# Three re-orderings in a chunked recurrent layer: aggregated statistics, an earlier row transpose, a later residual add

## The diff under test

In emit_pro, ten small VectorE operations that combine the four bn_stats results become one bn_aggr. In emit_mid, the row transposes augT and r1T with their copies (augrow on ScalarE, r1aug on VectorE) and the broadcast rep1 are recorded ahead of the 32 block transposes, not behind them. The four adds that write s leave emit_mid2 for a new function emit_slast, which the loop calls behind emit_big_evacs of the first half.

```diff
@@ emit_pro
-            a1 = V([bn[3], bn[0], bn[1], bn[2]], lambda e: e.reduce_sum(st[:, 0:1], tb[:, 1:24:3], axis=AX))
...
-            b5 = V([b4, b3], lambda e: e.tensor_tensor(st[:, 4:5], st[:, 4:5], st[:, 3:4], OP.subtract))
-            c1_ = V([b5], lambda e: e.tensor_single_scalar(nw[:, 0:1], st[:, 4:5], EPS, OP.add))
+            ag = V([bn[0], bn[1], bn[2], bn[3]], lambda e: e.bn_aggr(st[:, 0:2], tb[:]))
+            c1_ = V([ag], lambda e: e.tensor_single_scalar(nw[:, 0:1], st[:, 1:2], EPS, OP.add))
             c2_ = V([c1_], lambda e: e.reciprocal(st[:, 5:6], nw[:, 0:1]))
-            c3_ = V([c2_], lambda e: e.tensor_tensor(st[:, 6:7], st[:, 4:5], st[:, 5:6], OP.mult))
+            c3_ = V([c2_], lambda e: e.tensor_tensor(st[:, 6:7], st[:, 1:2], st[:, 5:6], OP.mult))
@@ emit_mid, ahead of the transposes (the same lines are removed behind them)
+            rc["augT"] = T([rc["inv0"], dep_prow, dep_prow2, L["eyef"]],
+                           lambda e: e.transpose(prow[:], st[:, 11:12], eyef[:]), inc=True)
+            dep_aug_free = R[c - 2].get("bigb") if c >= 2 else None
+            rc["auge"] = S([rc["augT"], dep_aug_free],
+                           lambda e: e.activation(augrow[c % 2][:], prow[:], AF.Identity, bias=0.0, scale=1.0))
+            rc["r1T"] = T([nwd, rc["auge"], L["eyef"]],
+                          lambda e: e.transpose(prow[:], st[:, 8:9], eyef[:]), inc=True)
+            rc["r1a"] = V([rc["r1T"], c_r1a], lambda e: e.tensor_copy(r1aug[0:1, :], prow[:]))
...
+            rc["rep1"] = T([rc["r1a"], c_o32, dep_prep],
+                           lambda e: e.matmul(prep1[:], ones32row[:], r1aug[0:1, :], start=True, stop=True, skip_group_check=True), inc=True)
@@ emit_mid2 / emit_slast
                 rc[f"wup{q}"] = wu
+            return
+
+        def emit_slast(c):
+            rc = R[c]
             sb_ = s_t[c % 2]
+            wdst = [pb4, pff[0], pff[1], pff[2]]
...
             for q in range(NQ):
                 slast = V([rc[f"wup{q}"], dep_s_free, slast], lambda e, q=q: e.tensor_tensor(
                     sb_[:, 512 * q:512 * (q + 1)], x2_t[:, 512 * q:512 * (q + 1)], wdst[q][:], OP.add))
             rc["s1"] = slast
-            return
@@ the loop
                 emit_mid2(c)
                 emit_big_evacs(c, 0)
+                emit_slast(c)
                 emit_big_half(c, 1)
```

More of the change, by code:

```diff
@@ L503, in emit_mid @@
             nwd = rc["st0"]
+            dep_prow = R[c - 1].get("rm2e") if c >= 1 else None
+            dep_prow2 = R[c - 1].get("s1") if c >= 1 else None
+            rc["augT"] = T([rc["inv0"], dep_prow, dep_prow2, L["eyef"]],
[6 more added lines that the diff above has]
+            rc["r1a"] = V([rc["r1T"], c_r1a], lambda e: e.tensor_copy(r1aug[0:1, :], prow[:]))
+            if TRUNC == 221:
+                rc["last"] = [rc["r1a"], rc["auge"]]
+                return
+            dep_prep = R[c - 1].get("hf1") if c >= 1 else None
+            rc["rep1"] = T([rc["r1a"], c_o32, dep_prep],
+                           lambda e: e.matmul(prep1[:], ones32row[:], r1aug[0:1, :], start=True, stop=True, skip_group_check=True), inc=True)
+            if TRUNC == 222:
+                rc["rep1e"] = V([rc["rep1"]], lambda e: e.tensor_copy(u_sb[0:8, :], prep1[0:8, :]))
+                rc["last"] = [rc["rep1e"]]
+                return
             tb2 = [pb2, pb4]
@@ L839, in build_nc @@
                         emit_mid2(c)
+                        if "last" not in R[c]:
+                            emit_slast(c)
                 if TRUNC == 3:
```

## The computation

```python
xn = _layernorm(x)                        # (16, 2048, 2048), f32
# s: recurrent block on xn
xh = layernorm(xn, gamma, beta)
u  = einsum('bsd,dr->bsr', xh, W_in) + b_in            # r = 8
h  = scan(h[t] = sigmoid(decay_logit) * h[t-1] + u[t])
x2 = xn + einsum('bsr,rd->bsd', h, W_out) + b_out + xh * D_skip
hf = relu(einsum('bsd,dr->bsr', layernorm(x2, gamma, beta), W_down) + b_down)   # r = 32
s  = x2 + einsum('bsr,rd->bsd', hf, W_up) + b_up
# g: 8-bit fake-quantized 2048 x 2048 layer on xn
y  = relu(einsum('bsd,df->bsf', fake_quant(xn), fake_quant(kernel)) + fake_quant(bias))
g  = silu(fake_quant(y))
return x + s * g
```

## The kernel as it stood

| | |
|---|---|
| time, median of 2 runs | 2380.14 us (2362.9 to 2397.38) |
| profiled execution | 2357.13 us, span of its slowest core 2355.6 us |
| busy PE / DVE / ACT / POOL | 58% / 50% / 31% / 13% of the span |
| chain that ended last, by engine | DVE 37%, PE 27%, issue 16%, ACT 12%, POOL 3% |
| granted TensorE clock, mean of a core | 0.724 to 0.725 on all 8 cores |

### Profiler output for the unedited kernel

One profiled execution on the slowest core, in us unless ns is written; L12 is line 12 of the kernel. 1 busy time (PEld: TensorE's weight loads), 2 busy tenths in 40 slices (PEclk: granted clock), 3 DMA queues, 4 the chain that ended last, 5 costly groups with the idle time before them and its releaser, 6 DMA issues.

```text
span 2355.6 us, 27628 instructions; the slowest of 8 cores (2353.2 to 2355.6 us)
## 1 busy us (share of the span) xinstructions
PE 1360.3 (58%) x5025; PEld 578.7 (25%) x5025; DVE 1185.4 (50%) x3143; ACT 732.3 (31%) x772; POOL 298.7 (13%) x132
## 2 busy tenths in 40 slices
PE   1343343366666666666666666666666666666664
PEld 0222222222222222222222222222222222222221
DVE  4333333345555555555555555555555555555552
ACT  0211212123333333333333333333333333333332
POOL 0000000001111111111111111111111111111111
PEclk9999999996666666666666666666666666666666
DMA  1112121101111111111111111111111111111110
GB/s 23 46 40 50 36 53 37 54 1 37 36 36 37 36 36 36 37 36 36 36 36 36 37 36 37 36 36 37 36 37 37 37 36 38 43 37 37 36 37 27
DMA packets 56496, 86.51 MB, mean 37 GB/s; under 512 B 11118, under 2 KB 44014, under 8 KB 52206
## 3 DMA queue, kind: packets, MB, share of 16 engines
q1 hardware_dynamic: 56348, 84.75, 14.7%
HBM read 51.17 MB, written 33.55 MB: 36 GB/s over the span
## 4 chain that ended last, share of the span: by engine, by line
DVE 37%; PE 27%; issue 16%; ACT 12%; POOL 3%; DVEq 2%; SPq 1%; ACTq 0%; DMA 0%; POOLq 0%
PE py L710 12%; DVE x2tmp L616 4%; DVE x L617 4%; POOL s L797 3%; PE pb L410 3%; DVE t L450 3%; PE pb L376 3%; DVE st L484 3%; PE pb L578 3%; DVE s L687 3%; ACT xn L478 3%; DVEq L73 2%; DVE t L727 2%; DVE u_sb L586 2%; ACT g L792 2%
## 5 line engine op out<-in xcount | busy, mean ns | idle before, releaser
L710 PE MATMUL py<-kq,ixqT 128*128 128x512 bf16 x2048 | 592.1, 461 | 163.1 <-DVE t L730 131.8
L797 POOL TENSOR_TENSOR s<-g,s 128x1024 f32<-128x1024 f32 x64 | 150.1, 2346 | 2035.7 <-ACT g L792 1987.8
L710 PEld LDWEIGHTS py<-kq,ixqT 128*128 128x128 bf16 x2048 | 234.3, 114 | 526.3 <-issue 377.6
L641 ACT ACTIVATE sqscr<-x 128x512 f32<-128x512 f32 x128 | 80.6, 630 | 413.8 <-DVE x L617 411.4
L466 ACT ACTIVATE st<-nw 128x2 f32<-128x2 f32 x32 | 6.6, 206 | 613.6 <-DVE nw L465 613.5
L522 PE MATMUL pb<-eyeb,xnb 128*128 128x128 bf16 x512 | 118.6, 244 | 127.9 <-DVE xnT L526 86.9
L801 POOL TENSOR_TENSOR o<-s,x 128x1024 f32<-128x1024 f32 x64 | 149.7, 2340 | 17.5 <-POOL s L797 17.5
L539 PE MATMUL pb<-eyeb,qbf 128*128 128x128 bf16 x512 | 125.8, 265 | 12.1 <-ACT qbf L494 1.4
L413 DVE CAST kq<-pb 128x512 bf16<-128x512 f32 x64 | 44.3, 692 | 161.0 <-PE pb L410 161.0
L543 DVE CAST ixqT<-pb 128x512 bf16<-128x512 f32 x128 | 88.6, 692 | 49.5 <-PE pb L539 49.5
L484 DVE TENSOR_REDUCE st<-xn 128x1 f32<-128x2048 f32 x32 | 73.1, 2286 | 77.0 <-ACT xn L478 77.0
(11 more groups left out here) (183 smaller groups left out, 1901.1 us busy)
## 6 DMA issues: line engine op xcount, KB each, us to landing
x<-L_attn_x SPq DMA_DIRECT2D x32, 1024.0 KB, 8.4
out<-o SPq DMA_DIRECT2D x64, 512.0 KB, 3.4
xn<-L_ffn_kernel SPq DMA_DIRECT2D x128, 64.0 KB, 2.4
s<-L_ffn_kernel SPq DMA_DIRECT2D x128, 64.0 KB, 2.3
wint<-L_attn_W_in SPq DMA_DIRECT2D x16, 4.0 KB
wdnt<-L_attn_W_down SPq DMA_DIRECT2D x16, 16.0 KB
x<-L_attn_W_up SPq DMA_DIRECT2D x1, 256.0 KB
eyef<-c_eye_f SPq DMA_DIRECT2D x1, 64.0 KB
```

What stands on the lines that cost most here:

```text
L641: sq.append(S(deps, lambda e, q=q: e.activation(sqscr[:], x2_t[:, 512 * q:512 * (q + 1)], AF.Square, bias=0.0, scale=1.0, accum_out=st[:, ...
L710: mmlast = T(deps, lambda e, j=j, qq=qq, fofs=fofs, ixb=ixb: e.matmul(py[qq][:], ixb[:, 128 * j:128 * (j + 1)], kq[:, D * j + fofs:D * j + ...
L797: sg = G([e4, rc["s1"], rc.get("tap_s")], lambda e, h=h: e.tensor_tensor(sb_[:, 1024 * h:1024 * (h + 1)], g_t[:], sb_[:, 1024 * h:1024 * ( ...
```

## Measured

The edit cost 8.6% of the run time.

The changed kernel takes 2564.07 us (median of 9 runs, 2563.19 to 2570.39) against 2362.98 us (median of 8 runs): slower, ratio 1.0858, 95% interval 1.084 to 1.0877. That is 201 us, or 6.5 us for each of the 31 steps from chunk to chunk. The profiled execution took 2567.2 us. Single runs are longer when the cores of one die show a lower granted clock (one of 13 further runs of the kernel before took 2387.9 us, with 0.706 on that die and 0.725 on the other), and the median of the kernel before is 2380.14 us over its first two runs, 2362.98 us over eight and 2357.17 us over the 13 of the experiments.

What follows compares the result with a forecast made beforehand. The prediction took a chain across the engines, with no engine filled, to set the pace. 8.1 + 0.4 - 1.4 = 7.1 us a chunk, times 31 = 220 us on 2357 us: about 2580 us, 2540 to 2625.

Steps and rivals of the forecast that it cites:

- The path: On TensorE, r1T waits for augrow, written behind ScalarE's SiLU work, and all 32 transposes wait behind r1T.
- 8.1 us for the transposes: TensorE's 32 transposes move from beside the SiLU work to behind it, costing 8.1 us a chunk.
- 0.4 us for a hand-over: Between rep1 and L578, the hand-over to and from VectorE costs some 0.4 us a chunk.
- 1.4 us back from the statistics: One bn_aggr replaces ten small operations between L451 and L461; everything that follows comes about 1.4 us earlier.
- nothing for the later adds: Second half of L710 starts about 3.5 us sooner, but TensorE then blocks at r1T: idle time moved, no gain.
- The reason given: For the later adds: VectorE has the same work ahead of the next chunk's statistics, so the 3.5 us gains nothing.
- The other side: augrow done before ScalarE's SiLU work, TensorE never blocks, L578 5.6 us a chunk earlier: about 2185 us; faster by over 2%: 0.03.

## Looking back

### Why the prediction was right

The main cause: the change puts a short matmul that waits for ScalarE ahead of 32 transposes that do not. r1T overwrites the PSUM row that ScalarE copies into augrow, and ScalarE does that copy only behind the previous chunk's SiLU work. TensorE runs its matmuls in the order written, so it stands idle 12.7 us a chunk ahead of r1T (404.8 us in all, 84.0 us in the kernel before) and does the transposes afterwards. The number that shows it: with r1T written into another PSUM bank, so that it no longer waits for augrow, and the order as in the changed kernel, the kernel took 2285.64 us in place of 2564.07 us. The Trainium skill states the rule in "PSUM — Partial Sum Buffer", section "Engine vs sequencer instructions": the queues of the other three engines are strict FIFOs, and matmuls start and complete in program order. By that rule the transposes cannot pass r1T, and the trace agrees: none of them starts in the 12.91 us of the wait in the chunk looked at.

The forecast was 2580 us, 2540 to 2625; 2564.07 us was measured. The path was as forecast. The sum a chunk was 8.1 us for the transposes, 0.4 us for a hand-over, 1.4 us back from the statistics and nothing for the later adds, 7.1 us; the two medians make 201 / 31 = 6.5 us, the two profiled spans 6.8 us.

- 8.1 us of transposes moved behind the SiLU work plus 0.4 us of hand-over, 8.5 us in all: the trace has 8.48 us (augrow to the matmuls of u, 1.66 us before, 10.14 us after). The transposes took 8.25 us of it, from the start of their first at 1522.36 us to the first matmul of u at 1530.61 us, and the hand-over 0.23 us. With the rows moved in the kernel before, and nothing else, the time rose from 2357.17 us to 2613.68 and 2635.45 us in two runs, 8.3 and 9.0 us a chunk.
- 1.4 us back from bn_aggr. From the first of the small operations behind bn_stats to the add of EPS it was 1.60 us and is 0.37 us now, 1.23 us less. With the rows put back behind the transposes, and bn_aggr and the later adds kept, the kernel took 2309.46 us, 1.54 us a chunk under the kernel before.
- Nothing from the later adds, which let the second half of the large product start earlier. With them alone the kernel took 2355.89 us, ratio 0.9996, and the second half did start 3.4 us sooner after its wait (0.68 us of idle time in place of 4.05 us). The reason given, that VectorE has the same work ahead of the next statistics, was not quite right: those started 0.65 us earlier, since VectorE no longer waits for the product that s is made of, and the first half of the large product, longer by as much at the low clock, gave it back. The nothing is in part luck.
- What the sum lacked in one direction: some 1 us a chunk less between the matmuls of u and the large product (1.10 us in the chunk looked at, 0.95 us in the mean). A small VectorE operation on u (tensor_scalar on u_sb, 8 x 128) took a median of 1.316 us in the kernel before and 0.274 us in the changed one, since it now comes when GpSimd has finished.
- What it lacked in the other: from the start of the large product to the product for s it is 1.08 us a chunk more in the mean. Nearly all of it is the first half of the large product, 8.68 us before and 9.69 us after in the mean of 32 chunks, as TensorE's clock rises later (in the chunks looked at some 4.2 us into it, 3.4 us before). Together with the 0.65 us these two leave some 0.5 us a chunk less. That they largely cancel is luck; the size of the main term is not.

```profile
L586 DVE TENSOR_SCALAR u_sb<-u_sb,c x32: 274/1316/1377, 494.4 to 2295.1; 8x128 f32<-8x128 f32 x32
```

```profile
L577 DVE TENSOR_SCALAR u_sb<-u_sb,c x32: 273/274/276, 496.7 to 2507.7; 8x128 f32<-8x128 f32 x32
```

The other side was put at 2185 us, 5.6 us a chunk under the kernel before, if augrow came ahead of the SiLU work and TensorE never blocked. That order on ScalarE was not tried. The run with r1T in another bank, in which TensorE does not block on augrow either, took 2285.64 us. There augrow is still late, and two things were not in that figure: the copy of the r1 row (r1aug) stands behind the previous chunk's evacuation on VectorE, so that TensorE waits 2.84 us for it ahead of the transposes, and the small operations on u and h then run against GpSimd (the cast into haug took 2.04 us in place of 0.21 us). How the 100 us divide between them was not measured.

### What to carry to other kernels

Before moving an instruction ahead of others on an engine, follow what it waits for to the place of that producer in its own engine's order: a short instruction that waits on another engine's late work holds everything recorded behind it. A wait that comes only from a shared buffer, as here the PSUM row, is worth a second buffer: 278 us of the changed kernel for one 1 x 128 row. With it the early rows even pay: the same kernel took 2309.46 us with the rows behind the transposes and 2285.64 us with them ahead and the second buffer. And an engine that starts earlier gains nothing as long as the next thing on the path starts when it did.

### What the runs showed of the hardware

Some small VectorE operations, with their operands in SBUF, wait for GpSimd. The eight-partition tensor_scalar on u_sb and the cast into haug take 0.27 and 0.21 us when GpSimd is idle. In the kernel before, the tensor_scalar that began at 1540.61 us took 1.00 us, to 1541.61, while a GpSimd sum of 128 x 1024 ran from 1539.19 to 1541.53 us:

```profile
1539.19 2.34 POOL L801 TENSOR_TENSOR o<-s,x 128x1024 f32<-128x1024 f32 x1 [0.26 <-POOL s L797]
...
1540.61 1.00 DVE L586 TENSOR_SCALAR u_sb<-u_sb,c 8x128 f32<-8x128 f32 x1
```

With r1T in another bank the cast began inside such a sum and took 2.04 us, to 1558.87, the sum ending at 1558.80 us. The copies out of PSUM beside them did not grow (0.28 us). The Trainium skill, "SBUF — State Buffer", section "SBUF: two separate sides", describes an exclusive lock on a port pair that VectorE and GpSimd share: whichever starts first has it for its whole instruction, and the other blocks. The two ends, 0.08 and 0.07 us behind GpSimd's, agree with that. The page names the lock for VectorE instructions in a mode that uses two ports or with two inputs in SBUF; whether these two ran in such a mode no row here shows.

TensorE's granted clock falls and rises inside each chunk, between its two levels of 1.2 and 2.4 GHz. The first half of the large product in two stretches (stretch, us; length, busy us and instructions of PE, PEld, DVE, ACT, POOL; granted clock as a share of full speed; DMA share; GB/s), before and changed:

```profile
1550.40:1553.80 3.40, 3.33 (x8) 1.27 (x9) 1.21 (x8) 1.83 (x3) 0.00 (x0) 0.50 0.00 0
1553.80:1559.70 5.90, 5.90 (x28) 2.42 (x26) 0.16 (x1) 0.38 (x2) 0.00 (x0) 0.99 0.01 3
```

```profile
1543.10:1547.30 4.20, 4.15 (x10) 1.57 (x11) 1.37 (x9) 2.21 (x4) 0.00 (x0) 0.50 0.02 4
1547.30:1552.70 5.40, 5.40 (x25) 2.17 (x23) 0.00 (x0) 0.00 (x0) 0.00 (x0) 1.00 0.00 0
```

In both the first half begins at 0.50, that is 1.2 GHz, behind a stretch with gaps and short matmuls, and reaches 2.4 GHz at different points: some 3.4 us in before the change and 4.2 us in after it. With the later adds alone it came later than 3.4 us too (0.50 from 1551.0 to 1554.4 us, 0.89 from there to 1560.9 us). The 32 transposes behind the wait in the changed kernel ran wholly at the low level (0.50 from 1522.3 to 1530.7 us). Why the rise comes at another point in each kernel was not tried, and whether it would move back with other work ahead of it stays open. In the mean of 32 chunks the first half took 8.68 us before, 9.69 us after and 9.33 us with the later adds alone, so the later rise is worth 0.7 to 1.0 us a chunk here.
